# Layer 3 of a graph network: the f1 row fetched through DRAM, one weight tile in eight made on ScalarE and GpSimd, and the layer 2 bound spread one tile later

### What does this kernel compute?

```python
def _L3_gnn_ref(x, adj, W, a):
    h = jnp.matmul(x, W)                       # 1024 x 64 per batch
    f1 = jnp.einsum('bnf,f->bn', h, a[:64, 0])
    f2 = jnp.einsum('bnf,f->bn', h, a[64:, 0])
    e = leaky_relu(f1[:, :, None] + f2[:, None, :], negative_slope=0.2)
    e = jnp.where(adj[None, :, :] > 0, e, NEG_BIG)
    return relu(jnp.matmul(softmax(e, axis=2), h))

for layer in (0, 1, 2, 3):
    h = jnp.maximum(_layernorm(x), 0.0)
    x = x + layer_ref[layer](h, ...)
```

### What was edited?

Layer 3, batches 4 to 15 (`by_row`): the f1 column is made with the node values and the f2 column in one TensorE pass, 66 wide (65 for the batches before). Both columns are copied by ScalarE to `f2` and transposed together by VectorE. SyncE stores the f1 part to DRAM in four transfers and loads it as a broadcast to all partitions, into the SBUF of layer 2's features. ScalarE makes the gain from there. Tile 4 of the eight weight tiles is made by three ScalarE passes, and GpSimd multiplies it with the mask. `V` has four buffers for three. In all of layer 3 the separate f2 pass is gone. Layer 2's bound is spread at `jt == 6`.

```diff
+            def f1_row(b):                      # SyncE
+                sp.wait_ge(f2_across, n + 1)
+                wait(sp, f1_in[par], 16 * nth)
+                for g in range(P // SQ):
+                    sp.dma_start(f1_dram[par].rearrange("(t g r) -> g t r", g=P // SQ, r=SQ)[g],
+                                 f2_turned[g * SQ + T:g * SQ + 2 * T, :]).then_inc(f1_sent, 16)
+                sp.wait_ge(f1_sent, 16 * (P // SQ) * (b - ROWS + 1))
+                wait(sp, shared_rows, 4 * (b - ROWS - 1))
+                sp.dma_start(f1_rows[:, par, :], f1_dram[par].partition_broadcast(P)).then_inc(f1_in[par], 16)
...
             for b in range(B):
+                if b + ROWS < B:
+                    f1_row(b + ROWS)
                 sp.wait_ge(x_done[3], b + 1)
                 sp.dma_start(ov[:, b], Xv[:, b]).then_inc(out_written, 16)
...
+                    if by_row(3, cur):          # GpSimd, unit cur
+                        pool.wait_ge(shared_rows, 4 * (cur - ROWS) + 4)
+                        pool.tensor_tensor(ring[:, SHARED, :], ring[:, SHARED, :], mask_t[:, SHARED, :], ALU.mult)\
+                            .then_inc(shared_done, 1)
...
+                if by_row(layer, b):            # ScalarE, gat_columns
+                    act.activation(f2[:, par, 0:2 * T].rearrange("p (f h t) -> p h t f", f=2, h=2),
+                                   V_ROW[:, :, :, 0:D + 2:D + 1], ACT.Copy).then_inc(f2_copied, 1)
...
+                if by_row(layer, b):            # ScalarE, gat_gain
+                    act.wait_ge(f1_in[par], 16 * ((b - ROWS) // 2 + 1))
+                    act.activation(f1_rows[:, par, :], f1_rows[:, par, :], ACT.Relu, bias=f2_peak[:, par:par + 1])\
+                        .then_inc(row_clamped, 1)
+                    act.wait_ge(row_clamped, b - ROWS + 1)
+                    act.wait_ge(weight_done, weights_until(layer, b - 2, T - 1))
+                    act.activation(S[par][:, :], f1_rows[:, par, :], ACT.Exp, bias=pair_lift[:, :], scale=SLOPE - 1.0)\
+                        .then_inc(gain_made, 1)
+                    return
...
+            def shared_weight(b):               # ScalarE
+                act.activation(neg_q[:, par:par + 1], pair_q[:, par, SHARED:SHARED + 1], ACT.Copy, scale=-1.0)\
+                    .then_inc(shared_rows, 1)
+                row = f1_rows[:, par, :]
+                act.activation(row, row, ACT.Exp, bias=pair_lift[:, :], scale=SLOPE - 1.0).then_inc(shared_rows, 1)
+                act.wait_ge(shared_rows, 4 * nth + 2)
+                act.activation(row, row, ACT.Relu, bias=neg_q[:, par:par + 1]).then_inc(shared_rows, 1)
+                act.wait_ge(shared_rows, 4 * nth + 3)
+                act.wait_ge(pv_done, tile_of(3, b - 1, SHARED) + 1)
+                act.activation(ring[:, SHARED, :], row, ACT.Identity, bias=pair_q[:, par, SHARED:SHARED + 1])\
+                    .then_inc(shared_rows, 1)
...
                     if cur + 1 < B:             # ScalarE, unit cur
                         gat_factors(3, cur + 1)
+                    if cur + 2 < B:
+                        gat_columns(3, cur + 2)
+                    if by_row(3, cur + 1) and cur + 1 < B:
+                        shared_weight(cur + 1)
...
+                if by_row(layer, b) and jt == SHARED:   # VectorE, gat_weights
+                    return
...
-                        if jt == 5 and cur + 2 < B:     # VectorE
+                        if jt == 6 and cur + 2 < B:
                             node_max(3, cur + 2)
...
-                    if jt == 2 and cur + 2 < B:         # TensorE
-                        gat_peak(layer, cur + 2)
+                    if layer == 3 and jt == 2 and cur + 2 < B:
+                        gat_columns(3, cur + 2)
...
-                if jt == 5 and after(u):                # TensorE, layer 2
+                if jt == 6 and after(u):
                     spread_bound(after(u))
```

More of the change, by code:

```diff
@@ L95, in gnn_stack @@
         h_t = sb("h_t", [P, 2, HALF])
-        V = sb("V", [P, 3, T, D + 2])
+        V = sb("V", [P, 4, T, D + 2])
         ring = sb("ring", [P, NW, N])
@@ L145, in gnn_stack @@
         on_rstd = sb("on_rstd", [P, T])
+        f1_rows = FA[:, :, :, :].rearrange("p b i n -> p (b i n)").bitcast(F32).rearrange("p (b n) -> p b n", b=2)
+        f1_dram = nc.dram_tensor("f1_dram", [2, N], F32, kind="Internal").ap()
+        neg_q = sb("neg_q", [P, 2])
         adj_rows = ring[:, :, :].bitcast(I32)
@@ L180, in gnn_stack @@
         V_FULL = AX_both[:, :, 0:T // 2 * D].rearrange("p h (t d) -> p h t d", t=T // 2)
+        V_GAT = AX_both[:, :, 0:T // 2 * (D + 1)].rearrange("p h (t d) -> p h t d", t=T // 2)
+        V_ROW = AX_both[:, :, 0:T // 2 * (D + 2)].rearrange("p h (t d) -> p h t d", t=T // 2)
         def halves_of(ap):
@@ L187, in gnn_stack @@
         consts = [
-            (w_gat[0:D, 0, 0:D], w_gat0), (w_gat[D:P, 0, 0:D], w_gat0),
-            (w_gat[0:D, 1, 0:D], w_gat3), (w_gat[D:P, 1, 0:D], w_gat3),
+            (w_gat[0:D, 0, 1:D + 1], w_gat0), (w_gat[D:P, 0, 1:D + 1], w_gat0),
+            (w_gat[0:D, 1, 1:D + 1], w_gat3), (w_gat[D:P, 1, 1:D + 1], w_gat3),
             (w_gat_t[:, 0, :], w_gat0_t), (w_gat_t[:, 1, :], w_gat3_t),
@@ L240, in gnn_stack @@
         f2_across = sem("f2_across")
+        f1_sent = sem("f1_sent")
+        f1_in = [sem("f1_in0"), sem("f1_in1")]
+        row_clamped = sem("row_clamped")
+        shared_rows = sem("shared_rows")
+        shared_done = sem("shared_done")
         f2_maxed = sem("f2_maxed")
@@ L322, in dot_tile_of, with by_row, weights_until @@
             return T * dot_unit_of(m // T) + m % T
+        ROWS = FIRST + 2
+        SHARED = 4
+        def by_row(layer, b):
+            return layer == 3 and b >= ROWS
+        def weights_until(layer, b, jt):
+            shared = max(b - ROWS, 0) + (1 if b >= ROWS and jt >= SHARED else 0) if layer == 3 else 0
+            return tile_of(layer, b, jt) + 1 - shared
         H0 = {0: 0, 2: B, 3: 2 * B}
@@ L335, in gat_buf @@
         def gat_buf(layer, b):
-            return 2 * ((b + layer // 3) % 2)
+            return 2 * (b % 2) if layer == 0 else (2, 3, 0)[b % 3]
         UNITS = []
@@ L405, in place_nodes, with place_columns @@
                 place(("GV", layer, b, half), half)
+        def place_columns(b):
+            place_nodes(3, b)
+            place_bias(3, b)
         def place_first_layer():
@@ L415, in place_first_layer, with place_last_layer @@
             for cur in range(B):
[L416 to L421, removed]
+                if cur + 1 < B:
+                    place_nodes(0, cur + 1)
+                if cur + 2 < B:
+                    place_peak(0, cur + 2)
+                if cur + 3 < B:
+                    place_norm(0, cur + 3)
+        def place_last_layer(cur):
             if cur + 2 < B:
-                place_peak(layer, cur + 2)
+                place_columns(cur + 2)
             if cur + 3 < B:
-                place_norm(layer, cur + 3)
+                place_norm(3, cur + 3)
         def place_values(u):
@@ L459, in gnn_stack @@
                 place_norm(3, 0)
-                place_peak(3, 0)
+                place_columns(0)
                 place_norm(3, 1)
@@ L463, in gnn_stack @@
                 place_pair("Z", u["b"], 0)
-        place_nodes(3, 0)
-        place_peak(3, 1)
+        place_columns(1)
         place_norm(3, 2)
-        place_nodes(3, 1)
-        place_f2(3, 2)
+        place_nodes(3, 2)
         place_pair("Z", B - 1, 2)
@@ L471, in gnn_stack @@
         place_norm(3, 3)
-        place_nodes(3, FIRST)
         place_values(LAST)
         place_bound(LAST)
[L475 to L483, removed]
+        for cur in range(FIRST - 1, B):
+            place_last_layer(cur)
         def stats_before(layer):
@@ L957, in gat_below @@
                     .then_inc(elu_exp, 1)
-            def gat_factors(layer, b):
-                gat_columns(layer, b)
-                gat_gain(layer, b)
             def gat_columns(layer, b):
@@ L969, in gat_columns, with gat_factors, gat_exponents @@
                     act.wait_ge(ax_full[k], at + 1)
-                act.activation(halves_of(V[:, buf, :, 1:D + 1]), V_FULL, ACT.Copy).then_inc(gat_v_copied, 1)
+                if layer == 3:
+                    act.wait_ge(f2_across, n - 1)
+                if by_row(layer, b):
+                    act.activation(f2[:, par, 0:2 * T].rearrange("p (f h t) -> p h t f", f=2, h=2),
+                                   V_ROW[:, :, :, 0:D + 2:D + 1], ACT.Copy).then_inc(f2_copied, 1)
+                elif layer == 3:
+                    act.activation(f2[:, par, 0:T].rearrange("p (h t) -> p h t", h=2), V_GAT[:, :, :, 0], ACT.Copy)\
+                        .then_inc(f2_copied, 1)
+                made = V_ROW if by_row(layer, b) else V_GAT
+                act.activation(halves_of(V[:, buf, :, 1:D + 1]), made[:, :, :, 1:D + 1] if layer == 3 else V_FULL,
```

(104 more changed lines are left out.)

4 lines of the change are left out of this document (3 added, 1 removed).

### What did one profiled run look like?

The page is one execution under the profiler, slowest core; times in us unless marked ns, Lnnn a source line. Parts: engine busy times, 40 slices in busy tenths (PEclk is TensorE's granted clock), DMA queues, the critical chain, the costliest instruction groups (busy, mean ns, idle before and its releaser), DMA issues.

```text
span 1891.1 us, 92116 instructions
## 1 busy us (share of the span) xinstructions
PE 1829.5 (97%) x42280; PEld 1522.2 (80%) x42280; DVE 1676.5 (89%) x2048; ACT 1282.5 (68%) x2050; POOL 906.2 (48%) x684
## 2 busy tenths in 40 slices
PE   7999899999999999999999999999999999999998
PEld 6887799987878777787877878778787877877887
DVE  6999899778888999988899888999989899878998
ACT  5998667346777677777777777777777777754332
POOL 6888999622232443424344242442424344264653
PEclk8999999999999999999999999999999999999999
DMA  7000000011111112121121212111111111101111
GB/s 192 4 4 4 3 3 2 2 33 39 31 32 37 35 36 37 36 36 36 36 36 33 40 31 37 31 36 36 36 36 36 37 36 36 36 3 25 26 32 31
DMA packets 134322, 61.02 MB, mean 32 GB/s; under 512 B 122416, under 2 KB 122672, under 8 KB 133936
## 3 DMA queue, kind: packets, MB, share of 16 engines
q1 hardware_dynamic: 131712, 54.55, 14.2%
q10 hardware_dynamic: 2224, 0.59, 0.1%
HBM read 8.98 MB, written 4.19 MB: 7 GB/s over the span
## 4 chain that ended last, share of the span: by engine, by line
PE 65%; DVE 17%; POOL 7%; ACT 5%; issue 4%; DMA 0%; ACTq 0%; POOLq 0%; DVEq 0%
PE S L1930 21%; PE ACC L1949 20%; DVE ring L1517 9%; PE S L1907 8%; PE ACC L1747 7%; PE AX L1992 3%; ACT ring L1110 3%; PE AX L1965 2%; DVE ring L1357 2%; DVE norm L1546 1%; DVE HL L1535 1%; PE AX L1727 1%; POOL above L656 1%; PE S L1804 1%; PE AX L1737 1%
## 5 line engine op out<-in xcount | busy, mean ns | idle before, releaser
L1517 DVE TENSOR_TENSOR ring<-ring,mask_self_t 128x1024 f32<-128x1024 f32 x640 | 864.5, 1369 | 59.6 <-ACT ring L1110 54.2
L1110 ACT ACTIVATE ring<-S,dot_bias 128x1024 f32<-128x1024 f32 x640 | 711.0, 1114 | 277.4 <-PE S L1930 234.7
L1949 PEld LDWEIGHTS ACC<-V,ring 128*64 128x64 f32 x20480 | 707.4, 138 | 109.5 <-issue 14.1
L1949 PE MATMUL ACC<-V,ring 128*64 128x65 f32 x20480 | 708.5, 222 | 0.1
L1930 PE MATMUL S<-FA 128*64 128x512 f16 x5120 | 666.2, 380 | 1.0 <-ACT ring L1110 0.8
L1930 PEld LDWEIGHTS S<-FA 128*64 128x64 f16 x5120 | 263.6, 110 | 141.1 <-issue 11.4
L1357 DVE SCALAR_TENSOR_TENSOR ring<-S,pair_q,mask_t 128x1024 f32<-128x1024 f32 x256 | 313.7, 1272 | 9.1 <-ACT S L988 5.3
L1747 PEld LDWEIGHTS ACC<-V,ring 128*64 128x64 f32 x8192 | 254.8, 139 | 56.9 <-DVE ring L1357 29.5
L1747 PE MATMUL ACC<-V,ring 128*64 128x65 f32 x8192 | 271.6, 225 | 21.5 <-DVE ring L1357 11.7
L835 POOL TENSOR_TENSOR EV_both<-score,recip 128x512 f32<-128x512 f32 x64 | 96.8, 1513 | 248.9 <-DVE score L1527 248.8
L1907 PE MATMUL S<-parts,mask_t 128*128 128x128 bf16 x3072 | 172.4, 219 | 3.3 <-DVE o L1494 2.3
(11 more groups left out here) (156 smaller groups left out, 2063.6 us busy)
## 6 DMA issues: line engine op xcount, KB each, us to landing
FA<-FA SPq DMA_DIRECT2D x160, 128.0 KB, 2.3
X<-in_x SPq DMA_DIRECT2D x16, 256.0 KB, 5.1
ring<-in_adj SPq DMA_DIRECT2D x8, 512.0 KB, 9.3
out_x<-X SPq DMA_DIRECT2D x16, 256.0 KB, 2.6
FA<-HL SPq DMA_TRANSPOSE x80, 3.1
wh<-in_wh_t ACTq DMA_DIRECT2D x2, 64.0 KB, 7.0
bh_bc<-in_bh ACTq DMA_DIRECT2D x1, 128.0 KB, 9.8
w_gat<-in_w_gat ACTq DMA_DIRECT2D x4, 16.0 KB, 3.7
```

Of the source, the lines that this page charges most:

```text
L1110: act.activation(ring[:, jt, :], S[jt % 2][:, :], ACT.Exp, bias=dot_bias[:, n % 2:n % 2 + 1])\
L1517: dve.tensor_tensor(ring[:, jt, :], ring[:, jt, :], mask_self_t[:, jt, :], ALU.mult)\
L1949: last = pe.matmul(acc_of(t)[rows, :], ring[:, jt, t * P + c * CUT:t * P + (c + 1) * CUT], V[:, n % 3, jt, 1:D + 2], start=(jt == 0 and t ...
```

### What were the times without the change?

| quantity | before |
|---|---|
| median of three runs | 1895.51 us |
| profiled execution, its own time | 1892.89 us |
| profiled execution, span | 1891.1 us |
| mean granted TensorE clock | 0.994 of full |
| TensorE matmul busy | 1829.5 us (97%) |
| VectorE busy | 1676.5 us (89%) |
| ScalarE busy | 1282.5 us (68%) |
| GpSimd busy | 906.2 us (48%) |
| chain that ended last | TensorE 65%, VectorE 17%, GpSimd 7%, ScalarE 5% |

### Faster or slower?

Change in run time: -1.6%.

The changed kernel takes 1865.22 us (median of four, 1863.98 to 1866.02) against 1895.72 us before. The ratio is 0.9837, 95% interval 0.9822 to 0.9853: faster by 1.6%, some 30 us. The forecast was 1885.5 us with a range of 1869 to 1903.

A forecast was written before the change was run, and what follows sets the result against it. VectorE set layer 3's pace before, the 10.2 us DRAM loop after; TensorE set layer 2's. Some 8 us from units plus 6 from the bound made 14, less some 4 left 10: 1885.5 us, range 1869 to 1903.

The forecast's parts named there:

- The step that failed: Layer 2: TensorE waited for the bound 6.3 us before matmuls, 13.0 before weight loads, latter partly hidden; 6 us gained.
- VectorE sets layer 3's pace, and TensorE has a microsecond to spare: Last layer: VectorE fills the 10.93 us from one sum copy to the next; TensorE has about a microsecond spare.
- the prediction's 18: Layer 3, twelve units from batch 4: VectorE alone would allow about 9.35 us per unit, 1.6 less, 18 in all.
- The f2 pass and VectorE's copy: Layer 3 units from batch 4: VectorE loses the f2 copy with its wait, about 0.4 us; TensorE loses the f2 pass.
- fewer settled units at the seams and a fuller ScalarE: Deduction of some 4 us from the 14 us sum of gains, leaving 10.
- The loop through DRAM: Layer 3 units: stores 3.6 us, load 3.5, gain 2.2, copy, transpose and signals about 0.9; loop 10.2 us.
- the forecast 0.7 us per unit: Layer 3: the 10.2 us loop beats the 10.93 us unit by 0.7, some 8 us over the units.
- What the row gives: Layer 3, twelve units from batch 4: the change takes the f1 matmuls from TensorE, which has about a microsecond to spare.

### Why was the prediction right in direction and too small?

**Main cause.** Layer 2's bound is spread over the partitions by TensorE; the change moves that one tile later. This edit alone, put into the kernel before, took it from 1894.17 to 1877.99 us, ratio 0.9908 (0.9889 to 0.9926), and shortened layer 2 by 15.0 us, just what the whole change did there. TensorE, which sets layer 2's pace, had reached the spread before VectorE had the maximum, 45 times in the run, for 19.3 us together.

**The step that failed.** The prediction took TensorE's wait for this bound as "partly hidden behind matmuls still running" and counted 6 us of it, the part put down to matmuls (6.3 us), not the 13.0 us put down to weight loads. The edit alone gave 16 us. A late weight load made the matmul behind it late, though its record shows no gap. In the stretch that shrank by 15.1 us, matmuls lost 6.7 us of "busy" time with the same instructions (1218.6 to 1211.9), and the time that the spread's own matmuls alone covered fell from 13.7 to 6.8 us. The Trainium skill, page "Perfetto Trace Analysis", section "Tensor Engine Instruction (MATMUL, LD_WEIGHTS)", says that the end of a TensorE instruction in the profile is computed, from its size and an SBUF delay, and not observed. No run here shows how the end is made up; these traces agree in so far as the summed busy time is no measure of work: it changed with the waits while the instructions stayed the same. Had both waits been summed, the term would have been 19.3 us and the forecast about 1872 us.

**VectorE sets layer 3's pace, and TensorE has a microsecond to spare.** The first half of this step is right, and shown: with the f1 row through DRAM but all eight weights on VectorE, the kernel took 1874.54 us, no better than the 1871.61 us without row and shared weight, and settled units took 10.53 us in both. With the shared weight and no row it took 1866.65 us. Moving one weight in eight off VectorE is worth 5.0 to 5.5 us. The second half is wrong. With one weight less on VectorE and the same work on TensorE, units took 10.38 us and no less, so TensorE had 0.15 us to spare at 10.53. (Twelve units at 1.6 us would also be 19 us, not the prediction's 18; nothing hangs on it.)

**The f2 pass and VectorE's copy.** The prediction had 0.4 us per unit for it: a settled unit went from 10.93 to 10.53 us when that alone was changed beside the spread. That the copy on VectorE paid for this, and not the pass on TensorE, is in part argued: the runs took both away together. For it speaks that taking the f1 matmuls off TensorE as well left the unit at 10.53 us. The prediction also took 4 us off the sum for fewer settled units at the seams and a fuller ScalarE. The seam in fact gave 3.6 us with the whole change, and 3.5 of it by this part at the same granted clock (80.0 to 76.5 us, both at 0.98). That sign was wrong, and after the wait for the bound it is the second term that made the forecast small: 7 to 8 us of it. By the medians the part is worth 6.4 us (1877.99 to 1871.61).

**The loop through DRAM.** The prediction gave the unit a loop of 10.2 us, 7.1 of it stores and load. In a late unit stores and load took 6.4 us, so the term was a little too large. The Trainium skill, page "DMA: Bandwidth & Descriptors", section "Anatomy of one DMA — SWDGE (gpsimd) path", has a fit of about 2.0 us plus bytes over 436 GB/s. By that an estimate for 512 KB is 3.2 us. The trace has 4.1, and the measurement decides; this load was issued from SyncE, while the page's fit is for loads from GpSimd. A gain of about the forecast 0.7 us per unit came: nine late units took 96.0 us, for 102.3 before and 101.3 with the later spread alone. But the reason is another, so that the size came out right is luck. Units take 9.60 us when undisturbed, and with a quarter of the load, which lands 1.1 us sooner, still 9.60; so the loop isn't what sets the pace. They take up to 11.08 us when TensorE idles in the midst of a tile with no wait shown, 5.5 us in those nine.

**What the row gives.** The prediction saw the f1 matmuls leave a TensorE that had room. But with the shared weight alone TensorE is the limit at 10.38 us. Without f1's 1.09 us on TensorE a unit can take 9.60, but the 512 KB load of each batch gives it back. With a quarter of it loaded, the idle time fell from 5.5 to 0.8 us and layer 3's last 14 units from 147.1 to 142.2 us. (The whole times, 1861.42 us against 1865.22, are of two sessions, and their ratios to the kernel before, 0.9830 and 0.9837, have overlapping intervals.) So the row through DRAM ends at nothing measurable (1865.22 with it, 1866.65 without; their ratios' intervals overlap).

**Why TensorE idles.** Its instructions came late. They arrive in DMA packets of 16 KB on a queue of their own, on the same 16 DMA engines: 327 packets for some 83,900 TensorE instructions in the changed kernel, so one packet is about 256 of them. Five of the six pauses in the nine late units, 4.8 of the 5.5 us, end at such a boundary (us from the span's start):

| row landed | instruction packet, start to end | TensorE resumes | pause |
|---|---|---|---|
| 1746.57 | 1746.68 to 1747.61 | 1749.09 | 0.72 |
| 1780.37 | 1780.71 to 1781.65 | 1782.97 | 1.60 |
| 1789.52 | 1790.02 to 1790.94 | 1792.32 | 0.55 |
| 1812.10 | 1812.08 to 1812.96 | 1814.39 | 1.16 |
| 1821.08 | 1821.69 to 1822.62 | 1824.00 | 0.81 |

```profile
1782.97 4.77 PE L1849 MATMUL ACC<-V,ring 128*64 128x65 f32 x156 [1.60 <-issue]
```

Each time the packet started only as the row landed, and TensorE resumed 1.3 to 1.5 us after the packet had landed. The five places are whole multiples of 256 TensorE instructions apart. The same holds for all four pauses with the row but no shared weight (1.3 to 1.6 us after the packet), for the one with a quarter of the load, and for the one with the loads into an unread buffer. That the load held the packet back is read from this coincidence, and from the quarter of the load, which left one pause of the five.

**The parts together**, by medians of one chip: spread 16.2 us, f2 with the node values 6.4, shared weight 5.0, row nothing; 27.5 us of 30.5 (1895.72 to 1865.22, another session). Starts vary by up to 4.8 us among the traces, so the last 3 us can't be told from that.

**What stays open.** Why the same loads into an unread buffer, with f1 on TensorE, brought one such pause of 1.0 us and not five; layer 3 grew by 1.9 us there. Nor is it shown whether the row would pay if its load were kept clear of the instruction packets.

### What carries over to other kernels?

Where TensorE sets the pace, add its idle time before weight loads to that before matmuls, and treat it all as real until a run says otherwise. It was 19 us of 1895, and one constant won 16 of them. A wait that returns in every unit is cheap to lift when its consumer has a tile of slack, as VectorE has here with its read at tile 6. When work is taken off two engines, price each alone: the first only exposes the second, and a transfer that relieves the second has to be priced with its disturbance too, here of TensorE's own instructions.

### What did the runs show of the hardware?

- Summed busy time of the same 26,800 or so matmuls was 1218.6 us with the waits for the bound and 1211.9 us without. "Busy" of TensorE holds stalls.
- A 512 KB broadcast of one 4 KB row in DRAM to 128 partitions landed in 4.1 us (median of 12), a 128 KB one in 3.0 us. A 256 KB store issued 0.4 us behind them went from 2.6 to 4.5 and 3.5 us.
- Four stores of 1 KB to DRAM took 2.2 us from the first issue to the issue of the load that waits for them (1814.82 to 1817.03), 2.5 in another unit (1836.53 to 1838.98).
- With 512 KB loads in every unit TensorE idled up to 1.6 us within a tile, with no semaphore to wait for: 4.5 to 5.5 us in nine units where the row was used, 1.0 where it went to an unread buffer, 0.8 with 128 KB, none without loads.
- Eleven of these twelve pauses end where a 16 KB packet of TensorE's instructions begins, 1.3 to 1.6 us after that packet landed. In the changed kernel's five, the packet started within 0.7 us of the landing of the 512 KB row.
- The seam between layers 2 and 3, with the same work in two kernels, took 76.5 us at a granted clock of 0.98 of full and 75.2 us at 1.00.
